# Causal mask of attention: from products on TensorE to VectorE's maximum and an index select on POOL

### What is the reference?

```python
x = x + _layernorm(_L0_attn_ref(_layernorm(x), Wqkv, Wo))
x = x + _layernorm(_L0_ffn_ref(_layernorm(x), wg, w1, v1, w2))   # 32 experts, top 8, FF = 96
# inside the attention: 16 heads of 16 columns, rotary q and k
scores = jnp.einsum('bhqd,bhkd->bhqk', q, k) / math.sqrt(D)
causal = jnp.tril(jnp.ones((S, S), dtype=bool))
scores = jnp.where(causal, scores, -jnp.inf)
attn = jax.nn.softmax(scores, axis=-1)
op = jnp.einsum('bhqk,bhkd->bhqd', attn, v)
```

### What was edited?

The mask products and the bf16 pair are no longer used. In `maxima`, VectorE first reduces the columns left of the diagonal block (where there are any), waits for that result, and then makes one pass over each diagonal block (one head at a time): add the mask, write the sum back, and take the maximum, starting from the left maximum. The maximum is kept with its sign, and `cut_maxima` negates it. The transposed scores are no longer masked before the exponential; a new POOL step sets the weights under the mask to zero by an index select, one for each row block, and the product with the values waits for it.

```diff
+LEFTS = sum(r > 0 for entries in WAVES for h, r, col in entries)
+            def mask_weights(n):
+
+                G, b, g, w = wave(n)
+                pool.wait_ge(exp_done, n + 1)
+                for h, r, col in WAVES[w]:
+                    diagonal = probs[:, n % RING, :, col:col + P]
+                    last = nc.gpsimd.affine_select(diagonal, diagonal, [[0, 2], [1, P]], ALU.is_ge, 0.0,
+                                                   base=0, channel_multiplier=-1)
+                last.then_inc(masked, 1)
...
             for H in SLOTS:
+                if H % 2 and 0 <= H // 2 < LAST_WAVE:
+                    mask_weights(H // 2)
...
                 S = score_banks(n)
-                if w == 2:
-                    last = nc.vector.tensor_reduce(negmax[:, :, :, 1], S[:].rearrange("p a (h l) -> p a h l", h=2),
-                                                   AXX, ALU.max, negate=True)
-                else:
-                    for h, r, col in WAVES[w]:
-                        last = nc.vector.tensor_reduce(negmax[:, :, h, r], S[:, :, col:col + P * (r + 1)],
-                                                       AXX, ALU.max, negate=True)
+                if n == 0:
+                    dve.wait_ge(s_masks, 1)
+
+                for e, (h, r, col) in enumerate(WAVES[w]):
+                    if r > 0:
+                        nc.vector.tensor_reduce(leftmax[:, :, e], S[:, :, col:col + P * r], AXX, ALU.max).then_inc(left_done, 1)
+                        dve.wait_ge(left_done, LEFT[w][e] + n // NWAVE * LEFTS)
+                    for par in range(2):
+                        diagonal = S[:, par, col + P * r:col + P * (r + 1)]
+                        last = nc.vector.tensor_tensor_reduce(
+                            diagonal, diagonal, mask_s[:], 1.0,
+                            leftmax[:, par, e:e + 1] if r > 0 else -3.0e38, ALU.add, ALU.max, rowmax[:, par, h, r:r + 1])
                 last.then_inc(max_done, 1)
...
-                nc.vector.tensor_copy(maxhl[:, 0].bitcast(F32R), flat).then_inc(maxh_ready, 1)
+                nc.vector.tensor_scalar(maxhl[:, 0].bitcast(F32R), flat, -1.0, None, ALU.mult).then_inc(maxh_ready, 1)
                 dve.wait_ge(maxh_ready, G + 1)
-                nc.vector.tensor_tensor(maxhl[:, 1], flat, maxhl[:, 0], ALU.subtract).then_inc(maxl_ready, 1)
+                nc.vector.scalar_tensor_tensor(maxhl[:, 1], flat, -1.0, maxhl[:, 0], ALU.mult, ALU.subtract).then_inc(maxl_ready, 1)
...
-                for par in range(2):
-                    add_masks(S[:, par], [col + P * r for h, r, col in WAVES[w]], ident_b, mask_b)
-                for h, r, col in WAVES[w]:
+                for e, (h, r, col) in enumerate(WAVES[w]):
                     for par in range(2):
...
-                                                ks[rows, k, h, 0:L], start=False, stop=True, skip_group_check=True)
+                                                ks[rows, k, h, 0:L], start=(e == 0), stop=True, skip_group_check=True)
...
-                for par in range(2):
-                    add_masks(SW[:, par], [col for h, r, col in WAVES[w]], mask_b, ident_b)
...
-                pe.wait_ge(exp_done, NWAVE * (G + 1))
+                pe.wait_ge(masked, NWAVE * (G + 1))
```

More of the change, by code:

```diff
@@ L44 @@
 LAST_WAVE = NWAVE * GROUPS
+LEFTS = sum(r > 0 for entries in WAVES for h, r, col in entries)
+LEFT = [[sum(r > 0 for entries in WAVES[:w] for h, r, col in entries) + sum(r > 0 for h, r, col in WAVES[w][:e + 1])
+         for e in range(len(WAVES[w]))] for w in range(NWAVE)]
 PLACE = {(h, QT - 1 - r): (w, col) for w, entries in enumerate(WAVES) for h, r, col in entries}
@@ L129, in build @@
         mask_b = sb("mask_b", [P, P], BF16)
-        negmax = sb("negmax", [P, 2, 2, QT])
+        mask_s = sb("mask_s", [P, P])
+        rowmax = sb("rowmax", [P, 2, 2, QT])
+        leftmax = sb("leftmax", [P, 2, 2])
         maxhl = sb("maxhl", [P, 2, 16])
@@ L211, in build @@
         score_psum = sem("score_psum")
+        s_masks = sem("s_masks"); left_done = sem("left_done"); diag_done = sem("diag_done")
         max_done = sem("max_done")
@@ L217, in build @@
         exp_done = sem("exp_done")
+        masked = sem("masked")
         pv_psum = sem("pv_psum")
@@ L638, in constants @@
                 nc.vector.tensor_copy(mask_b[:], mask_f).then_inc(s_prep, 1)
+                nc.vector.tensor_copy(mask_s[:], mask_f).then_inc(s_masks, 1)
             def project(t, step):
@@ L691, in cut_maxima @@
                 wait(dve, maxT_psum, G)
-                flat = negmax[:].rearrange("p a h i -> p (a h i)")
-                nc.vector.tensor_copy(maxhl[:, 0].bitcast(F32R), flat).then_inc(maxh_ready, 1)
+                flat = rowmax[:].rearrange("p a h i -> p (a h i)")
+                nc.vector.tensor_scalar(maxhl[:, 0].bitcast(F32R), flat, -1.0, None, ALU.mult).then_inc(maxh_ready, 1)
                 dve.wait_ge(maxh_ready, G + 1)
-                nc.vector.tensor_tensor(maxhl[:, 1], flat, maxhl[:, 0], ALU.subtract).then_inc(maxl_ready, 1)
+                nc.vector.scalar_tensor_tensor(maxhl[:, 1], flat, -1.0, maxhl[:, 0], ALU.mult, ALU.subtract).then_inc(maxl_ready, 1)
             def normalise(G):
@@ L909, in weigh @@
                         last = nc.tensor.matmul(SW[:, par, col:col + N], ks[rows, k, h, j * P:(j + 1) * P],
-                                                qs[rows, k, h, j * P:], start=False, stop=True, skip_group_check=True)
+                                                qs[rows, k, h, j * P:], start=(e == 0), stop=True, skip_group_check=True)
                 last.then_inc(weigh_psum, 1)
```

### What did one profiled run look like?

The page is one execution under the profiler, slowest core; times in us unless marked ns, Lnnn a source line. Parts: engine busy times, 40 slices in busy tenths (PEclk is TensorE's granted clock), DMA queues, the critical chain, the costliest instruction groups (busy, mean ns, idle before and its releaser), DMA issues.

```text
span 732.6 us, 11871 instructions
## 1 busy us (share of the span) xinstructions
PE 682.9 (93%) x4148; PEld 495.4 (68%) x4148; DVE 488.3 (67%) x837; ACT 316.7 (43%) x530; POOL 433.2 (59%) x332
## 2 busy tenths in 40 slices
PE   6869979898899999999999999999799999999994
PEld 2534535455467776777677777778688788888884
DVE  4767747666568675648686565767755777867775
ACT  2303434634445354455444455544344444444441
POOL 2312111334155475855476776667999788898864
PEclk9979999978899999999999999999999999999998
DMA  3895645622463434353542324344434555455530
GB/s 119 221 255 162 161 122 132 160 84 46 91 187 100 128 101 125 111 142 100 137 140 73 111 88 132 111 130 122 137 112 140 147 165 157 140 178 158 165 81 29
DMA packets 78399, 95.26 MB, mean 130 GB/s; under 512 B 8868, under 2 KB 51364, under 8 KB 78340
## 3 DMA queue, kind: packets, MB, share of 16 engines
q1 hardware_dynamic: 69312, 89.45, 42.8%
q10 hardware_dynamic: 9028, 5.05, 2.3%
HBM read 79.20 MB, written 15.20 MB: 129 GB/s over the span
## 4 chain that ended last, share of the span: by engine, by line
PE 72%; DVE 9%; POOL 7%; issue 5%; DMA 3%; ACT 1%; SPq 1%; ACTq 0%; POOLq 0%; DVEq 0%
PE GU L984 31%; PE AC L1016 15%; PE OB L923 5%; PE AC L826 4%; PE SW L909 3%; PE SW L864 2%; PE SW L883 2%; PE SIDE L826 2%; POOL qkTl L446 2%; DVE negmax L685 2%; PE GU L883 2%; DMA qk_dram<-qkTl 1%; PE SIDE L820 1%; POOL sin_xnT L456 1%; POOL w13l L437 1%
## 5 line engine op out<-in xcount | busy, mean ns | idle before, releaser
L446 POOL TENSOR_TENSOR qkTl<-rope_cos,qkTh 128x512 fp32r<-128x512 f32 x96 | 130.5, 1359 | 112.2 <-ACT qkTh L579 111.9
L984 PE MATMUL GU<-xh,w13h 128*128 128x512 f32 x384 | 159.8, 416 | 4.4 <-DVE rope_cos L756 2.9
L984 PE MATMUL GU<-xl,w13h 128*128 128x512 f32 x384 | 151.5, 395 | 0.0
L984 PE MATMUL GU<-xh,w13l 128*128 128x512 f32 x384 | 151.4, 394 | 0.0
L437 POOL TENSOR_TENSOR w13l<-w13f,w13h 128x768 fp32r<-128x768 f32 x64 | 131.1, 2049 | 22.5 <-ACT w13h L563 22.5
L517 ACT ACTIVATE probs<-SW 128x1024 f32<-128x1024 f32 x80 | 82.1, 1026 | 120.6 <-PE SW L909 112.0
L572 ACT ACTIVATE rope_cos<-GU 128x512 f32<-128x512 f32 x96 | 57.4, 598 | 177.0 <-PE GU L984 165.2
L760 DVE TENSOR_TENSOR rope_cos<-rope_cos,wqkv_sb 128x512 f32<-128x512 f32 x96 | 125.7, 1309 | 3.3
L756 DVE SCALAR_TENSOR_TENSOR rope_cos<-rope_cos,GU 128x512 f32<-128x512 f32 x96 | 65.5, 683 | 59.0 <-ACT rope_cos L572 58.9
L984 PEld LDWEIGHTS GU<-xh,w13h 128*128 128x128 f32 x384 | 72.4, 189 | 24.1 <-issue 6.2
L984 PEld LDWEIGHTS GU<-xh,w13l 128*128 128x128 f32 x384 | 72.2, 188 | 17.1
(11 more groups left out here) (111 smaller groups left out, 976.5 us busy)
## 6 DMA issues: line engine op xcount, KB each, us to landing
w13f<-w SPq DMA_DIRECT2D x64, 384.0 KB, 3.4
w2f<-w SPq DMA_DIRECT2D x32, 384.0 KB, 3.6
wqkv_sb<-gT_dram SPq DMA_DIRECT2D x64, 192.0 KB, 3.3
wqkv_sb<-gT_dram SPq DMA_DIRECT2D x64, 128.0 KB, 3.6
qs<-qk_dram SPq DMA_DIRECT2D x32, 192.0 KB, 3.9
ks<-qk_dram SPq DMA_DIRECT2D x32, 192.0 KB, 4.8
qk_dram<-qkTh SPq DMA_DIRECT2D x32, 128.0 KB, 2.4
qk_dram<-qkTh ACTq DMA_DIRECT2D x32, 128.0 KB, 2.8
```

The lines of the kernel that those rows point to most:

```text
L446: nc.gpsimd.tensor_tensor(hidl[:, s % 2], hid[:, s % 2], f32(hidh[:, s % 2]), ALU.subtract).then_inc(hidl_ready, 1)
L984: last = nc.tensor.matmul(GU[:, part], w[:, r % 2, kc, (2 * j + part) * P:(2 * j + part + 1) * P], xx[:, kc, t0:t0 + SEQ], start=(kc == 0 ...
```

### How long did it take before?

| | before |
|---|---|
| time, median of 3 | 735.41 us |
| profiled execution, its time | 734.38 us |
| its span | 732.6 us |
| TensorE busy | 682.9 us (93%) |
| VectorE busy | 488.3 us (67%) |
| ScalarE busy | 316.7 us (43%) |
| POOL busy | 433.2 us (59%) |
| chain that ended last | TensorE 72%, VectorE 9%, POOL 7%, issue 5% |

### What did the forecast say?

TensorE was taken to set the pace where the change acts (busy 119.81 of 120 us and 115.25 of 116 us). The sum was 735 - 30 + 15 = 720 us, range 698 to 752.

### Faster or slower?

Slower: a run takes 1.4% more time than it did.

| | before | after |
|---|---|---|
| time, median of the runs compared | 737.79 us (4 runs) | 748.12 us (4 runs) |
| ratio after / before | | 1.014, 95% interval 1.0085 to 1.0196 |
| span of the profiled execution | 732.6 us | 745.6 us |

The change is slower by 1.4%. The forecast was 720 us, and its range ended at 752 us; the direction was wrong.

A forecast was written before the change was run, and what follows sets the result against it.

The forecast's parts named there:

- What goes: 30 us of TensorE's path: Attention on TensorE: dropping 320 mask products (160 pairs) frees at most 40 us, perhaps 30 where TensorE is the limit.
- VectorE gets 2 to 3 us more in each of 16 groups: Score maxima on VectorE: fewer columns reduced (3.7 instead of 6.1 us), but sixteen passes of about 0.28 us added per group.
- the reader of the gate bank: Experts' gate bank: VectorE's maxima run ahead of the SiLU that frees it, which has about 1 us to spare.
- POOL's load: POOL, in front of the weight splits: 128 selects of 0.74 to 1.33 us each, 95 to 170 us.
- Both added loads are off the path on average; I give back 12 to 17 us: VectorE's and POOL's added work: hidden on average, except in stretches with closings, for which 12 to 17 us are given back.
- The closings: Stretches where token tiles are closed: there the added loads are not off the path; 12 to 17 us given back.
- The strongest way to the other side: POOL: selects cost 1.33 us or more, it is full from 240 us on, time 750 us; slower by over 1%: 0.30.

### Why was the prediction wrong?

**The measured outcome and its main cause.** The kernel took 748.12 us against 737.79 us, a ratio of 1.014. The main cause is that VectorE's maximum became longer where TensorE waits for it: with no mask products and with the selects, as in the change, but with the maximum taken by the plain reduces of before, the kernel took 729.5 us, 18.6 us less. The medians make a ladder (the kernel before, measured again beside each set of runs, took 736.7 to 737.8 us):

| kernel | us | step |
|---|---|---|
| before | 736.7 | |
| no mask products, plain maxima, no selects | 720.2 | -16.5 |
| the same with POOL's selects | 729.5 | +9.3 |
| the same with VectorE's masked passes: the change | 748.1 | +18.6 |

**"What goes: 30 us of TensorE's path": over-sized.** The 160 pairs of mask products were priced at 40 us by the spacing of 0.31 us between a pair and the scores behind it, and 30 of these were counted on. With all of them gone and nothing added it was 16.5 us. (The two profiled executions differ by 11.8 us only, since one lay above and the other below its median.) In the stage where attention and experts share the slots, 78 pairs were worth 280.5 - 268.7 = 11.8 us, where the estimate gives them about 19. The spacing of 0.31 us holds a gap of 0.21 us before the weight load that the trace puts down to issue, and such a gap can stay when the product goes (that this is where the rest went is argued, not shown): in the kernel without masks the weights for the scores are loaded after 0.36 us of such idle time:

```profile
300.65 0.19 PEld L922 LDWEIGHTS SW<-qs,ks 50*128 50x128 f32 x2 [0.36 <-issue]
```

In the stage of projection and attention before that (from the first exponential, near 65 us, to the first gate product of the experts), 72 pairs were worth nothing (the other 10 come earlier): 129.6 us with them, 129.3 us without. TensorE's mean granted clock there was 0.91 of 2.4 GHz with the products and 0.82 without, and some of the work that stayed got slower; the first product of the projection, 512 columns wide, as the kernel before has it in that stage (busy us, mean ns of one):

```profile
L826 PE MATMUL AC<-wqkv_sb,sin_xnT 128*128 128x512 f32 x28 | 13.8, 615 | 0.0
```

and the kernel without masks:

```profile
L843 PE MATMUL AC<-wqkv_sb,sin_xnT 128*128 128x512 f32 x28 | 16.5, 720 | 0.0
```

The rows of the mask products there add up to 26.5 us (9.0 + 8.7 + 4.3 + 4.1 + 0.4). Rows overlap, so this is compared with the sum of all rows of the stage: it fell from 143.0 to 127.5 us, by 15.5 us, and the work that stayed is listed with 11 us more. (Busy time without overlaps fell by 8.1 us, 115.96 to 107.89.) The Trainium skill (page "TensorE: Matmul & The Clock Gate", section "What's actually happening") says that "the default state is throttled, and activity releases the throttle"; a clock that falls as work is taken out agrees with it. Whether the stage would be shorter at the full clock was not shown; its idle time, too, grew from 13.6 to 21.4 us, and other waits may hold it.

**"VectorE gets 2 to 3 us more in each of 16 groups": right.** It got 529.0 - 488.3 = 40.7 us, 2.5 us in a group. A masked pass with its accumulator read starts 0.25 to 0.28 us behind the one before it, about as estimated. Nor did its longer maxima hold back the reader of the gate bank in the stage of attention and experts: TensorE waited 0.6 us for it, 0.3 us before. POOL's load was over-sized: 55 us of selects, against 95 to 170 us.

**"Both added loads are off the path on average; I give back 12 to 17 us": this is the step that failed.** The prediction took VectorE's longer maximum and POOL's selects as hidden behind TensorE, except in the stretches where token tiles are closed, and gave back 15 us for these, a figure that no row stood behind. The price was 27.9 us, 18.6 for VectorE and 9.3 for POOL. The average was read from stretches after 240 us, where TensorE has expert products to do while VectorE works. There it held: 17.2 us more on VectorE lengthened the stage of attention and experts by 1.7 us, no more than two executions can differ by chance, and TensorE waited 0.8 us in it for the maxima. In the stage before it there are no expert products. The scores of a wave go to the same two banks as those of the wave before, and wait for its maximum; a wave of two row blocks held VectorE for 1.91 us instead of 1.29 us. A like extra load, 19.5 us, lengthened this stage by 16.8 us (149.0 against 132.2 us). TensorE waited 16.9 us for maxima in it, against 5.8 us with the plain maxima and 3.3 us in the kernel before. The closings hardly explain it: only 4 of the 16 tiles are closed in this stage, and 8 in the one that lost 1.7 us. The spans of the two profiled executions differ by 22.1 us (745.6 and 723.5), the medians by 18.6 us; 3.6 us of the spans' difference lie before the first exponential (65.9 against 62.3 us), and most of that is chance, since the kernel with plain maxima and no selects has it at 65.4 us.

The low clock of that stage (0.77) is not the main cause: with the plain maxima it was still 0.80, and the stage took 132.2 us. With the mask products put back beside the masked passes it was 0.87, the stage as long (149.5 us), and the whole kernel 767.6 us. That the clock adds a part is not excluded. Of the 16.8 us, 10.2 are idle time of TensorE (33.0 against 22.8 us), and 6.6 are busy time for the same matmuls (641 and 640 in the record) at 0.77 against 0.80. And one pair of runs speaks for a cost of its own: with the selects in both, taking out the mask products of the transposed scores alone took the clock from 0.94 to 0.82 and made the stage longer, 139.8 against 131.8 us, with VectorE and POOL as busy as before (82.20 and 81.94, 54.93 and 54.60 us). No run explains that; it stays open.

**The strongest way to the other side, "the select costs 1.33 us or more and POOL is full": not what happened.** The select took 449 ns, and POOL was busy 65% of the span. That the time forecast for this case, 750 us, lies near the 748 us measured is luck. Yet the selects cost 9.3 us, or 4.9 us when added to the kernel before. In the traces of the kernels with selects TensorE has a wait in front of the value products that those without selects don't have. Without mask products and with plain maxima it reads in the stage of projection and attention (waited for: us in total, times, longest):

```profile
PE OB L938 <- issue: 2.5, 3, 1.2
...
PE OB L938 <- POOL probs L447: 0.4, 1, 0.4
```

With 3.5 us of the first kind in the stage of attention and experts that is 6.4 us; in the kernel before with the selects added it is 3.7 us (2.4 + 1.3). In the program the value products wait for a group's last select, so this is likely the larger part of the 9.3 and 4.9 us, though the trace names POOL for only 0.4 us of it. POOL takes its work in a fixed order, and the selects stand in front of what follows in their slot. It stood idle 47.5 us before selects whose exponentials weren't done:

```profile
POOL probs L447 <- ACT probs L536: 47.5, 19, 7.4
```

What these waits of POOL's cost is not shown: idle time of an engine that isn't full need not cost anything, and no run moved the selects to another place. The profiled executions with and without them can't place it either. They differ by only 2.7 us (723.5 and 720.8), since the one was the fastest of its four runs and the other the slowest. The direction was slower, by way of an engine whose load I had sized rightly and whose place in the loop I had not looked at.

### What carries over to other kernels?

Sum a change stage by stage. Nearly the same extra work on a helper engine was nearly free where TensorE had independent work to fill the wait (1.7 us for 17.2 us) and cost nearly its full length where a bank is refilled only after that engine has read it (16.8 us for 19.5 us). And the spacing of two products was more than dropping the first one gave (19 us estimated, 11.8 measured, and nothing in the stage before): look at the issue gap in it, and at whether the stage holds its clock without it. For an operation added to a helper engine look also at who waits for its result: 55 us of selects on an engine busy 65% of the span still cost 5 to 9 us.

### What did the runs show of the hardware?

- Removing the small bf16 mask products lowered the granted TensorE clock of the projection and attention stage: 0.91 to 0.82 with VectorE's work the same and no selects, and 0.94 to 0.80 with selects in both (the kernel before with selects added, against the one with plain maxima and no mask products). It is no chance of one execution: over the whole span the clock was 0.962 to 0.972 in 25 runs of the kernel before, and 0.947 to 0.952 in the 4 without mask products and selects. (The stage's own figure varies: 0.91 and 0.94 for the kernel before and the same with the selects added, whose products are the same.) The two lengths of each pair are nearly equal: 129.6 and 129.3 us, 131.8 and 132.2 us. With only the products of the transposed scores removed, and selects in both, the clock fell from 0.94 to 0.82 and the stage grew from 131.8 to 139.8 us.
- The clock stood at one of two levels: of 80 windows of 1 us in this stage of the kernel after, 39 read 1.00 and 30 read 0.50 of 2.4 GHz.
- An add-and-maximum pass of 128x128 in the score banks is listed as 357 ns and an accumulator read of 142 ns, but runs at one in 0.25 to 0.28 us back to back.
- An index select of 128x256 on POOL took 449 ns on average (median 409 ns). From 240 to 360 us of the kernel before, an operation on two tensors of that size took 738 ns on the same engine, and one with two per-partition scalars 1330 ns (whole span: 830 and 1258 ns).
